# Key and query operand rows interleaved by term in a cross-attention kernel

## The chip, the cores and the metric

The kernel runs on one core of one Trainium2 chip. The metric is device time in microseconds (us); of several runs the median counts.

## The reference

Inputs are `x` (32 batches x 100 rows x 128) and a context (32 x 1444 x 128), all in 32-bit floats. The reference is a cross attention with 16 heads of 8 columns, followed by a mixture of experts:

```
q = layernorm(x) @ wq.T ; k = ctx @ wk.T ; v = ctx @ wv.T      # per batch, split into 16 heads of 8
x = x + softmax(q k^T / sqrt(8)) v @ wo.T + bo
x = x + moe(layernorm(x))        # moe: each row picks one of 8 experts by argmax of its logits,
                                 # layer norm, 128 -> 512, relu, 512 -> 128, plus the row itself
```

Per batch the scores are 16 heads x 100 queries x 1444 keys, and each score is a product over only 8 columns.

## The kernel before

**Scores in split precision.** Keys and queries are each cut into three bf16 parts (high, middle, low: `kparts`, `qparts`). `TERMS` lists the six pairs of parts whose products are summed, `(0,0) (0,1) (0,2) (1,0) (1,1) (2,0)`. Two heads are handled together, so a pair of heads has 16 rows a term and 6 x 16 = 96 rows in all (`ROWS`). One bf16 matmul of line 1049 contracts over these 96 rows: 128 keys by 200 columns (100 queries for each of the two heads; `qs` holds zeros where the head does not match). The operand tiles are `ks[par]` (96 rows x 8 head pairs x 1536 keys) and `qs[par]` (96 rows x 8 pairs x 200), two of each, for even and odd batches (`par`). Rows 16t to 16t+15 hold term t.

**How the operands get there.** A part sits in SBUF with one row for each of the 128 columns, and the operand tiles need 16 rows with the head pairs side by side. So the parts go through DRAM: `operands(kb, par, recycled)` on SyncE (SP) stores `kparts` to `k_dram` (line 411, after GpSimd's last key split, line 292), stores the three query parts to `q_dram` (line 414, after VectorE's query split, line 601), waits for both stores (lines 416 to 418), waits until the batch before the last has finished its scores from the same tiles (`sc_ps`, line 421), and then loads: six key loads, one a term, each of 16 rows x 8 pairs x 1444 keys (line 424), and three query loads (line 427). `q_dram` is laid out so that consecutive terms of the same key part are consecutive rows; `RUNS` lists them as (first term, number): (0, 3), (3, 2), (5, 1), which makes query loads of 48, 32 and 16 rows. After the operands, `context` (line 406) loads a later batch's context.

**The order of the work.** TensorE goes through 16 units a batch. In unit u of batch b it runs the score matmuls of unit u + 2 (so from unit 14 on those of the next batch), then the jobs that `SLOT` puts beside that unit, and then the value matmuls of unit u (`weigh`, line 1071). The jobs are written out by hand: value projections of the next batch in units 0 to 2 (`values`, line 1006), key projections two batches ahead in units 3 to 7 (`keys`, line 987), the output projection (line 1015), transposes, queries and routing after that. ScalarE takes the exponential of each unit's scores (line 498). The first score of a batch waits for all loads of its operands: `ks_loaded` and `qs_loaded` (lines 1040 and 1041). The first batch has a table of its own, `FIRST_SLOT`, because it also prepares batch 1.

**What SP does.** Its queue is one sequence: context of batch b + 3 once the value projections of unit 2 are done, then `operands(b + 2)`. Its operands are prepared during one batch and loaded before the end of the next.

After the last batch the routed rows, which GpSimd has scattered to DRAM by expert, are read back in tiles of 128 and go through the experts; that stage does not use `ks` or `qs`.

Of the kernel before, what the change touches and what calls it, by code (L numbers as in the profile page):

```python
# [26 lines left out]
B, N, D = 32, 100, 128  # L27
M = 1444
H, HD = 16, 8
# [11 lines left out]
HP = H // 2  # L41
# [2 lines left out]
UB = 3  # L44
TERMS = [(0, 0), (0, 1), (0, 2), (1, 0), (1, 1), (2, 0)]
ROWS = len(TERMS) * 2 * HD
RUNS = [(0, 3), (3, 2), (5, 1)]
AHEAD = 2
PSLOTS = 4
THRESHOLD = 60.0  # L50
# [31 lines left out]
def job(b, name, kind):  # L82

    at = FIRST_JOB[kind] + KINDS[kind].index(name)
    if kind == "middle":
        return (b - 1) * len(JOBS) + at
    if kind == "again":
        return b * len(KINDS[kind]) + at
    return at
# [17 lines left out]
def build(nc, x, ctxT, wqT, wkT, wvT, woT, wox, sides, bo, centT, pack, w2, b2, ident, rank, headmask, lower, ids, first_row,  # L107
          prefix, tile_row, pad_row, out):
    with ExitStack() as stack:
# [3 lines left out]
        def sems(names):  # L113
            return [stack.enter_context(nc.semaphore(n)) for n in names.split()]
# [49 lines left out]
        class Carver:  # L164
# [21 lines left out]
        ks = [cut([ROWS, HP, MPAD], BF16) for _ in range(2)]  # L186
        qs = [cut([ROWS, HP, 2 * N], BF16) for _ in range(2)]
# [27 lines left out]
        QW = HP * 2 * N  # L215
        q_dram = [nc.dram_tensor(f"q_dram{i}", ((3 + HP - 1) * 2 * HD, QW), BF16).ap() for i in range(2)]
# [15 lines left out]
        ctx_loaded, ks_loaded, qs_loaded, row_stored = (  # L232
            sems(f"{n}0 {n}1") for n in ("ctx_loaded", "ks_loaded", "qs_loaded", "row_stored"))
# [149 lines left out]
        @block.sync  # L383
        def _(sp):
            def load(first, last):
                for name, dst, src in consts[first:last]:
                    sp.dma_start(dst, src).then_inc(loaded[name], 16)

            load(0, 1)
            sp.dma_start(ctx_s[0], ctxT[0]).then_inc(ctx_loaded[0], 16)  # L390
            load(1, 6)
            sp.dma_start(ctx_s[1], ctxT[1]).then_inc(ctx_loaded[1], 16)
            sp.wait_ge(pads_done, 6)
            sp.wait_ge(consts_ready, 4)

            more = q_dram[0].shape[0] - ROWS
            for p in range(2):
                sp.dma_start(q_dram[p][0:ROWS, :], qs[p].rearrange("r p n -> r (p n)")).then_inc(q_cleared, 16)
                sp.dma_start(q_dram[p][ROWS:, :], qs[p][0:more].rearrange("r p n -> r (p n)")).then_inc(q_cleared, 16)
            load(6, len(consts) - 3)  # L400
            sp.wait_ge(q_cleared, 4 * 16)

            def context(kb, par, jobs_done):

                sp.wait_ge(aux_ps, jobs_done)
                sp.dma_start(ctx_s[par], ctxT[bass.ds(kb, 1)].squeeze(0)).then_inc(ctx_loaded[par], 16)

            def operands(kb, par, recycled):

                sp.wait_ge(k_split, (kb + 1) * KC)  # L410
                sp.dma_start(k_dram[par].rearrange("t d m -> d t m"), kparts).then_inc(k_stored, 16)
                sp.wait_ge(q_split, kb + 1)
                for t in range(3):
                    sp.dma_start(bass.AP(q_dram[par].tensor, t * 2 * HD * QW, [[HD * QW + N, H], [QW, HD], [1, N]]),  # L414
                                 qparts[:, t, :]).then_inc(q_stored[t], 16)
                sp.wait_ge(k_stored, (kb + 1) * 16)
                for t in range(3):
                    sp.wait_ge(q_stored[t], (kb + 1) * 16)
                if recycled:

                    sp.wait_ge(sc_ps, (kb + 1) * UNITS)
                for t, (part, _) in enumerate(TERMS):
                    src = k_dram[par][part].rearrange("(p r) m -> r p m", p=HP)
                    sp.dma_start(ks[par][2 * t * HD:2 * (t + 1) * HD, :, 0:M], src).then_inc(ks_loaded[par], 16)  # L424

                for t0, n in RUNS:
                    sp.dma_start(qs[par][t0 * 2 * HD:(t0 + n) * 2 * HD],  # L427
                                 bass.AP(q_dram[par].tensor, 0, [[QW, n * 2 * HD], [2 * HD * QW + 2 * N, HP], [1, 2 * N]]))\
                        .then_inc(qs_loaded[par], 16)

            operands(0, 0, False)
            context(2, 0, job(0, "V2", "before") + 1)
            load(len(consts) - 3, len(consts) - 2)
            operands(1, 1, False)
            context(3, 1, job(0, "V2", "first") + 1)
            operands(2, 0, True)

            load(len(consts) - 2, len(consts))
            with sp.Fori(0, B // 2 - 2) as i:
                for p in range(2):  # L440
                    b = i * 2 + (p + 1)
                    context(b + 3, p, job(b, "V2", "middle") + 1)
                    operands(b + 2, 1 - p, True)
            operands(B - 1, 1, True)

            def store_pads(count):

                sp.wait_ge(pad_ready, count)
                for e in range(E):
                    row = sp.value_load(t_pad[0:1, e:e + 1], min_val=e * REGION, max_val=(e + 1) * REGION - PADS * P)  # L450
                    sp.dma_start(y_dram[bass.ds(row, PADS * P), :].rearrange("(a p) w -> p a w", p=P),
                                 pad_s[:, :].unsqueeze(1).to_broadcast([P, PADS, ROW])).then_inc(pads_stored, 16)

            store_pads(1)
            sp.wait_ge(flag_ready, 1)
            unbounded = sp.value_load(flag[0:1, 0:1], min_val=0, max_val=1)
            with sp.If(unbounded):

                sp.wait_ge(r_norm, B)
                sp.dma_start(x_s[:, :, :], x.rearrange("b n d -> n b d")).then_inc(g_x, 16)  # L460
                with sp.Fori(0, B) as b:

                    sp.wait_ge(g_v_ps, b + 1)
                    sp.dma_start(g_ctx, ctxT[b]).then_inc(g_ctx_loaded, 16)
                store_pads(2)
                sp.wait_ge(pads_stored, 2 * E * 16)

            def tile(k, j, reused):


                if reused is not None:

                    sp.wait_ge(out_stored[j % OB], reused)
                row = sp.value_load(table[0:1, 1, bass.ds(k, 1)], min_val=0, max_val=E * REGION)
                sp.dma_start(y_t[j], y_dram[bass.ds(row, P), :]).then_inc(y_loaded[j], 16)
                if reused is None or j % 2 == 0:
                    expert = sp.value_load(table[0:1, 0, bass.ds(k, 1)], min_val=0, max_val=E - 1)
                    sp.dma_start(w_t[j], pack[bass.ds(expert, 1)].squeeze(0)).then_inc(w_loaded[j], 16)


            sp.wait_ge(t_ready, 2)
            sp.wait_ge(rows_done, 1)
            for j in range(TB):
                tile(j, j, None)
            with sp.Fori(0, TILES // TB - 1) as i:
                for j in range(TB):
                    tile(i * TB + (TB + j), j, (i * (TB // OB) + j // OB) * 16 + 16)
# [492 lines left out]
        def _(pe):  # L980
# [56 lines left out]
            def scores(b, half, par, u, fresh):  # L1037

                if u == 0:
                    pe.wait_ge(ks_loaded[par], (half + 1) * len(TERMS) * 16)  # L1040
                    pe.wait_ge(qs_loaded[par], (half + 1) * len(RUNS) * 16)
                if not fresh:

                    pe.wait_ge(exp_done, b * UNITS + u - 1)
                for k in range(UB):
                    t, quad = divmod(UB * u + k, 4)
                    for i in range(2):
                        p = 2 * quad + i
                        last = nc.tensor.matmul(ps[:, UB * (u % 2) + k, i * 2 * N:(i + 1) * 2 * N],  # L1049
                                                ks[par][:, p, t * P:(t + 1) * P], qs[par][:, p, :],  # L1050
                                                start=True, stop=True)
                last.then_inc(sc_ps, 1)
# [25 lines left out]
            def batch(b, half, par, kind):  # L1078
# [41 lines left out]
                for u in range(UNITS):  # L1120
                    v = u + AHEAD
                    if v < UNITS:
                        scores(b, half, par, v, False)
                    elif not last:
                        scores(b + 1, other_half, other, v - UNITS, False)
                    beside(u)
                    weigh(b, par, u, last and v >= UNITS)
                    beside(u + 0.5)
# [32 lines left out]
            with pe.If(unbounded):  # L1161
                pe.wait_ge(loaded["wo"], 16)
                with pe.Fori(0, B // 2) as i:
                    for par in range(2):
# [40 lines left out]
                        n = job(b, "O", "again")  # L1205
# [113 lines left out]
```

## Time and profile before

| | us |
|---|---|
| median of 3 runs | 1088.76 (1085.46 to 1093.87) |
| the profiled execution | 1088.29 |
| its span | 1086.3 |
| TensorE matmul busy | 960.8 (88%), 11171 instructions |
| VectorE busy | 664.0 (61%) |
| ScalarE busy | 632.6 (58%) |
| GpSimd busy | 272.7 (25%) |
| mean granted TensorE clock | 0.948 |
| SP's transfer queue, share of the 16 transfer engines | 87.3% |

The span runs from the first to the last instruction; the 2.0 us between it and the profiled execution's time lie outside. Busy time of TensorE's matmuls is modelled from starts and is not a measure of how near the engine is to its peak. A granted clock of 1.00 is full speed.

### The profile page before, as it was taken

Reading aid. Unit: us, or ns where it says so; the run is one execution under the profiler, and the core shown is the slowest. Engines: PE = TensorE matmul, PEld = TensorE weight load, DVE = VectorE, ACT = ScalarE, POOL = GpSimd, SP = SyncE. Lnnn points to the kernel's source line nnn. Section 1 sums busy time; section 2 is a strip of 40 time slices with the busy share of each in tenths; the row PEclk is TensorE's granted clock in tenths of the full one; section 3 lists DMA queues with packets and bytes.
Section 4 is the critical chain, followed back from the end, with each engine's and each line's share of the span. In section 5 each row is a group of like instructions: output and inputs, shape, how many; then the busy total and the mean of one; then the engine's idle time right before and its main releaser. Section 6 shows DMA issues by size and latency. Waiting matters only on the chain.

```text
span 1086.3 us, 31101 instructions
## 1 busy us (share of the span) xinstructions
PE 960.8 (88%) x11171; PEld 610.6 (56%) x11172; DVE 664.0 (61%) x1794; ACT 632.6 (58%) x642; POOL 272.7 (25%) x462
## 2 busy tenths in 40 slices
PE   4386899999999999999999999999999999863994
PEld 2154555555556565565565556555655666533983
DVE  5064567777777777777676677667775777433331
ACT  0143566666666666666566666666665666650552
POOL 2020222222222222222222222222222222111664
PEclk8597899999999999999999999999998999995998
DMA  6968999999999999999999999999999999752771
GB/s 192 149 116 148 233 158 167 166 166 164 147 155 169 149 154 162 162 164 163 161 161 162 164 164 163 162 164 163 165 164 161 161 162 147 88 121 72 220 199 46
DMA packets 106576, 169.89 MB, mean 156 GB/s; under 512 B 48034, under 2 KB 59501, under 8 KB 106412
## 3 DMA queue, kind: packets, MB, share of 16 engines
q1 hardware_dynamic: 101676, 161.16, 87.3%
q0 software_dynamic: 3136, 5.08, 1.6%
q10 hardware_dynamic: 1728, 3.18, 1.0%
q8 instruction: 22, 0.36, 0.2%
q14 instruction: 14, 0.11, 0.0%
HBM read 122.18 MB, written 47.65 MB: 156 GB/s over the span
## 4 chain that ended last, share of the span: by engine, by line
PE 42%; DMA 34%; SPq 8%; DVE 6%; issue 5%; POOL 3%; ACT 1%; DVEq 0%; POOLq 0%; ACTq 0%
DMA arena<-q_dram 24%; PE ps L1049 14%; PE ps L1071 14%; DMA q_dram<-qparts 7%; PE ps L1006 5%; PE ps L987 4%; SPq L424 3%; DMA arena<-k_dram 2%; POOL out_x L372 1%; SPq L427 1%; SPq L414 1%; PE ps L1015 1%; PE ps L1240 1%; PE ps L1226 1%; POOL r_rstd L306 1%
## 5 line engine op out<-in xcount | busy, mean ns | idle before, releaser
L498 ACT ACTIVATE arena<-ps 128x1200 f32<-128x1200 f32 x512 | 594.4, 1172 | 370.8 <-PE ps L1049 370.5
L1049 PE MATMUL ps<-arena 96*128 96x200 bf16 x3072 | 358.4, 254 | 59.2 <-DMA arena<-q_dram 43.5
L1071 PE MATMUL ps<-arena 128*17 128x200 f32 x6144 | 365.5, 340 | 2.2 <-issue 2.1
L1049 PEld LDWEIGHTS ps<-arena 96*128 96x128 bf16 x3072 | 246.0, 100 | 194.3 <-issue 112.7
L1071 PEld LDWEIGHTS ps<-arena 128*17 128x17 f32 x6144 | 128.8, 96 | 159.8 <-issue 119.6
L292 POOL TENSOR_TENSOR arena<-arena 128x482 bf16<-128x482 f32 (+1 forms) x96 | 99.6, 1037 | 439.6 <-DVE arena L618 439.6
L1006 PE MATMUL ps<-wv_s,arena 128*128 128x128 f32 (+1 forms) x768 | 110.6, 285 | 0.0
L987 PE MATMUL ps<-arena,wk_s 128*128 128x482 f32 (+1 forms) x192 | 98.8, 599 | 5.9 <-DMA arena<-in_ctxT 5.9
L626 DVE COPY arena<-ps 128x512 f32<-128x512 f32 (+1 forms) x96 | 62.1, 647 | 68.4 <-PE ps L1006 68.4
L613 DVE CAST arena<-ps 128x482 bf16<-128x482 f32 (+1 forms) x96 | 63.2, 659 | 55.4 <-issue 27.7
L1006 PEld LDWEIGHTS ps<-wv_s,arena 128*128 128x128 f32 (+1 forms) x768 | 94.5, 192 | 3.9
L528 ACT ACTIVATE arena<-ps,arena 128x128 f32<-128x128 f32 x128 | 36.9, 368 | 63.2 <-PE ps L1226 60.8
L323 POOL DMA_INDIRECT y_dram<-row,slot_i x32 | 34.0, 1062 | 131.3 <-DVE slot_i L719 127.6
L615 DVE TENSOR_TENSOR arena<-ps,arena 128x482 f32<-128x482 f32 (+1 forms) x96 | 63.3, 659 | 3.3
L619 DVE TENSOR_REDUCE kmax<-arena 128x482 bf16 (+3 forms) x96 | 62.2, 647 | 0.0
L658 DVE RECIPROCAL arena<-arena 128x200 f32<-128x200 f32 x32 | 44.3, 1385 | 0.1
L618 DVE CAST arena<-arena 128x482 bf16<-128x482 f32 (+1 forms) x96 | 39.6, 412 | 3.3
L1226 PE MATMUL ps<-arena 128*128 128x128 f32 x256 | 37.1, 291 | 2.9 <-DVE arena L946 2.7
L372 POOL DMA_INDIRECT out_x<-arena x32 | 31.7, 990 | 27.5 <-POOL arena L369 26.7
L1240 PE MATMUL ps<-w_s,arena 128*128 x256 | 36.2, 287 | 2.3 <-ACT arena L528 2.1
L1226 PEld LDWEIGHTS ps<-arena 128*128 128x128 f32 x256 | 33.5, 204 | 4.3 <-DVE arena L946 4.1
L1240 PEld LDWEIGHTS ps<-w_s,arena 128*128 128x128 f32 x256 | 32.7, 200 | 4.0 <-issue 3.8
(108 smaller groups left out, 675.2 us busy)
## 6 DMA issues: line engine op xcount, KB each, us to landing
arena<-k_dram SPq DMA_DIRECT2D x192, 361.0 KB, 12.1
k_dram<-arena SPq DMA_DIRECT2D x32, 1083.0 KB
arena<-in_ctxT SPq DMA_DIRECT2D x32, 722.0 KB, 19.4
arena<-in_pack SPq DMA_DIRECT2D x20, 259.0 KB, 2.8
arena<-q_dram SPq DMA_DIRECT2D x32, 150.0 KB, 19.0
arena<-y_dram SPq DMA_DIRECT2D x32, 128.5 KB, 2.4
arena<-q_dram SPq DMA_DIRECT2D x32, 100.0 KB, 18.9
arena<-in_pack ACTq DMA_DIRECT2D x12, 259.0 KB, 3.6
```

Source lines behind the costliest of these rows:

```text
L292: nc.gpsimd.tensor_tensor(kparts[:, 2, m0:m0 + mn], krest[j][:, 0:mn], kparts[:, 1, m0:m0 + mn], ALU.subtract).then_inc(k_split, 1)
L498: nc.scalar.activation(probs[u % PSLOTS], ps[:, r:r + UB, 0:4 * N], ACT.Exp, scale=SCALE)\
L613: nc.vector.tensor_copy(kparts[:, 0, m0:m0 + mn], kp).then_inc(k_steps, 1)
L615: nc.vector.tensor_tensor(krest[j][:, 0:mn], kp, kparts[:, 0, m0:m0 + mn], ALU.subtract)\
L619: nc.vector.tensor_reduce(kmax[:, j, bass.ds(kb, 1)], kparts[:, 0, m0:m0 + mn], AX.X, ALU.max, apply_absolute_value=True).then_inc(kmax_do ...
L626: ins = nc.vector.tensor_copy(va[par][:, t0:t0 + whole, :, 0:VW - 1], ps[:, bank, 0:whole * D].rearrange("m (t p d) -> m t p d", t=whole, ...
L987: nc.tensor.matmul(ps[:, bank, 0:mn], wk_s[:, :], ctx_s[par][:, m0:m0 + mn], start=True, stop=True)\
L1006: last = nc.tensor.matmul(ps[0:mn, bank, k * D:(k + 1) * D], ctx_s[par][:, t * P:t * P + mn], wv_s[:, :], start=True, stop=True)
L1049: last = nc.tensor.matmul(ps[:, UB * (u % 2) + k, i * 2 * N:(i + 1) * 2 * N], ks[par][:, p, t * P:(t + 1) * P], qs[par][:, p, :], start=Tr ...
L1071: ins = nc.tensor.matmul(ps[q:q + VW, O_BANK, c:c + 2 * N], va[par][:, t, p, :], probs[at % PSLOTS][:, k // 2, (k % 2) * 2 * N:(k % 2 + 1) ...
L1226: ins = nc.tensor.matmul(ps[:, HIDDEN[j % 2] + c // 2, (c % 2) * P:(c % 2 + 1) * P], w[:, c * P:(c + 1) * P], f_x[j % 2], start=True, stop ...
L1240: last = nc.tensor.matmul(o, f_h[j % 2][:, c, :], w[:, c * D:(c + 1) * D], start=(c == 0), stop=(c == FC - 1))
```

## The change

The rows of the six terms are interleaved: term t now occupies rows t, t + 6, ..., t + 90 of `ks` and `qs`, instead of rows 16t to 16t + 15. A key load still carries one term, in 16 rows. A query load now carries one term too, so there are six of them instead of three, and the count that the scores wait for follows. Each row of `ks` still meets the same row of `qs`; the matmuls and their order are unchanged.

```diff
-RUNS = [(0, 3), (3, 2), (5, 1)]
 ...
                 for t, (part, _) in enumerate(TERMS):
                     src = k_dram[par][part].rearrange("(p r) m -> r p m", p=HP)
-                    sp.dma_start(ks[par][2 * t * HD:2 * (t + 1) * HD, :, 0:M], src).then_inc(ks_loaded[par], 16)
-
-                for t0, n in RUNS:
-                    sp.dma_start(qs[par][t0 * 2 * HD:(t0 + n) * 2 * HD],
-                                 bass.AP(q_dram[par].tensor, 0, [[QW, n * 2 * HD], [2 * HD * QW + 2 * N, HP], [1, 2 * N]]))\
-                        .then_inc(qs_loaded[par], 16)
+                    sp.dma_start(ks[par][t:ROWS:len(TERMS), :, 0:M], src)\
+                        .then_inc(ks_loaded[par], 16)
+
+                for t, (_, part) in enumerate(TERMS):
+                    sp.dma_start(qs[par][t:ROWS:len(TERMS)],
+                                 bass.AP(q_dram[par].tensor, part * 2 * HD * QW,
+                                         [[QW, 2 * HD], [2 * HD * QW + 2 * N, HP], [1, 2 * N]])).then_inc(qs_loaded[par], 16)
 ...
-                    pe.wait_ge(qs_loaded[par], (half + 1) * len(RUNS) * 16)
+                    pe.wait_ge(qs_loaded[par], (half + 1) * len(TERMS) * 16)
```

## Rows read from the trace of the kernel before

**Rows 1.** Page, part 4: chain that ended last, by engine and by line.

```profile
PE 42%; DMA 34%; SPq 8%; DVE 6%; issue 5%; POOL 3%; ACT 1%; DVEq 0%; POOLq 0%; ACTq 0%
DMA arena<-q_dram 24%; PE ps L1049 14%; PE ps L1071 14%; DMA q_dram<-qparts 7%; PE ps L1006 5%; PE ps L987 4%; SPq L424 3%; DMA arena<-k_dram 2%; POOL out_x L372 1%; SPq L427 1%; SPq L414 1%; PE ps L1015 1%; PE ps L1240 1%; PE ps L1226 1%; POOL r_rstd L306 1%
```

**Rows 2.** Waits: who waited for whom; us in total, times, longest us.

```profile
PE ps L1049 <- DMA arena<-q_dram: 43.5, 23, 23.4
...
SPq L411 <- POOL arena L292: 321.6, 31, 29.9
```

**Rows 3.** Page, part 6: DMA issues, count, KB each, median us to landing.

```profile
arena<-k_dram SPq DMA_DIRECT2D x192, 361.0 KB, 12.1
...
arena<-q_dram SPq DMA_DIRECT2D x32, 150.0 KB, 19.0
```

**Rows 4.** Stretches: busy by engine (instructions), then granted clock, DMA share, GB/s.

```profile
494.00:496.00 2.00, 2.00 (x32) 1.40 (x32) 0.97 (x6) 1.73 (x2) 0.02 (x1) 1.00 1.04 399
504.00:519.00 15.00, 14.92 (x192) 8.49 (x186) 11.98 (x30) 10.40 (x10) 5.16 (x9) 1.00 1.08 115
...
522.00:524.00 2.00, 2.00 (x26) 1.27 (x22) 0.72 (x5) 1.44 (x2) 0.00 (x0) 0.71 1.03 396
524.00:526.00 2.00, 2.00 (x23) 1.14 (x12) 0.57 (x1) 0.84 (x1) 1.06 (x1) 0.50 0.62 194
866.20:921.04 54.84, 54.19 (x666) 33.18 (x666) 39.73 (x107) 37.16 (x32) 13.96 (x25) 1.00 0.96 155
```

**Rows 5.** Line 424, first and sixth key load of one batch: issue, us to landing.

```profile
L424 SPq DMA_DIRECT2D arena<-k_dram x1: 318/318/318, 498.1 to 498.1; - x1
...
DMA to landing us min/median/max: 5.4/5.4/5.4
...
L424 SPq DMA_DIRECT2D arena<-k_dram x1: 430/430/430, 500.3 to 500.3; - x1
...
DMA to landing us min/median/max: 19.0/19.0/19.0
```

**Rows 6.** Line 427, second and third query load of that batch.

```profile
L427 SPq DMA_DIRECT2D arena<-q_dram x2: 511/534/557, 501.3 to 501.9; - x2
...
DMA to landing us min/median/max: 19.1/19.2/19.4
```

**Rows 7.** Timeline of SP's issues, that batch: start, us, what.

```profile
498.07 2.69 SPq L424 DMA_DIRECT2D arena<-k_dram  x6
500.80 1.65 SPq L427 DMA_DIRECT2D arena<-q_dram  x3
```

**Rows 8.** Timeline of SP's issues, key loads of the first two batches.

```profile
22.56 2.71 SPq L424 DMA_DIRECT2D arena<-k_dram  x6
...
67.44 3.38 SPq L424 DMA_DIRECT2D arena<-k_dram  x6
```

**Rows 9.** Timeline of TensorE, first two batches; in brackets the idle time before.

```profile
45.30 2.16 PE L1049 MATMUL ps<-arena 96*128 96x200 bf16 x12 [23.37 <-DMA arena<-q_dram]
...
77.89 1.07 PE L987 MATMUL ps<-arena,wk_s 128*128 128x480 f32 x2
89.66 1.16 PE L1049 MATMUL ps<-arena 96*128 96x200 bf16 x6 [10.69 <-issue]
...
95.78 1.27 PE L1006 MATMUL ps<-wv_s,arena 128*128 128x128 f32 x8
```

**Rows 10.** Timeline of TensorE, scores and value projections of later batches.

```profile
492.68 0.69 PE L1049 MATMUL ps<-arena 96*128 96x200 bf16 x6 [1.07 <-DMA arena<-q_dram]
...
496.07 1.08 PE L1006 MATMUL ps<-wv_s,arena 128*128 128x128 f32 x8
...
866.03 1.08 PE L1006 MATMUL ps<-wv_s,arena 128*128 128x128 f32 x8
...
920.87 1.08 PE L1006 MATMUL ps<-wv_s,arena 128*128 128x128 f32 x8
```

## The prediction

> **What bounds the kernel now.** I read the chain of waits first. A quarter of the span on it is transfers that bring operands back from DRAM, and the line after them is the score matmuls [rows 1]. The list of waits names the same pair: TensorE's score matmuls waited 23 times for the query transfers, 43.5 us in all, one of these 23.4 us long [rows 2]. That is 20.1 us over 22 waits apart from the first; the waits are short, but they come in nearly every batch.
>
> Next the transfers themselves. Six key loads and three query loads per batch go out on SP's queue [rows 3]. In one batch the first key load is issued at 498.1 and lands 5.4 us later, at 503.5; the sixth is issued at 500.3 and lands 19.0 us later, at 519.3 [rows 5]. They land one behind another, (519.3 - 503.5) / 5 = 3.16 us apart. One load is 16 x 8 x 2888 = 369,664 bytes, so this is 117 GB/s, and the table by stretch shows the same: 115 GB/s over fifteen microseconds with the transfer engines fully busy [rows 4]. The first load's 5.4 us less one step leaves 2.2 us that are fixed. The query loads land last at 501.9 + 19.1 = 521.0 [rows 6], 1.7 us behind the keys. From the first issue to the last landing it is 22.9 us here and 45.30 - 22.56 = 22.74 at the start [rows 8, 9]; call that time X. The stage with the key store and the context load of the same queue moves 399 GB/s [rows 4], so neither the queue, nor DRAM, nor runs of 2888 bytes hold the key loads to 117. What sets them apart is that each touches only sixteen neighbouring partitions.
>
> Last, what a batch costs when no operand is late. Near the end the value projections that open a batch (line 1006) start at 866.03 and, two batches on, at 920.87 [rows 10]: 27.42 us a batch, with TensorE busy for 54.19 of 54.84 us at full clock [rows 4]. The 27 batches from 95.78 [rows 9] to 866.03 took 28.53 us each. After a long wait the granted clock falls to 0.50, the lower of its two levels, for some microseconds [rows 4], and that is part of the excess.
>
> **The change part by part.** The key loads stay six in number and equal in bytes and runs; only the rows they write change, from 16t to 16t+15 to t, t+6, ..., t+90. The matmuls contract over the same 96 rows in another order, at no cost in time: shapes and counts are the same, and nothing else reads these tiles. The three query loads of 48, 32 and 16 rows become six of 16 rows with the same 768 runs of 400 bytes. The wait before the scores counts 96 instead of 48; no new wait is made.
>
> Issue: three query issues take 1.65 us, so three more take 1.65 us more on SP [rows 7]. Behind them on that queue stands the context issue, which is needed a batch later, and then SP's wait for the key split, 321.6 us over 31 times [rows 2], some 10 us each. That wait hides it; with no cover it would be 1.65 us a batch.
>
> X afterwards: no row shows a sixteen-row load that is spread. From below it is bounded by issue: 2.69 us for six key loads, 3.3 for six query loads, and 2.2 fixed, 8.2 us [rows 7]. From above it is bounded by no change, 22.7 us, and above that by a rival below. At the 399 GB/s of the stage that uses all partitions [rows 4], the 2.218 MB of keys take 5.6 us; with 1.7 for the queries and 2.2 fixed that is 9.5. I take **X = 10 us**, nearest to this row, since the bytes, queue and run length are those of the key store and only 96 rows in place of 128 are covered.
>
> The Trainium skill's SBUF — State Buffer, section Door 1: The DMA port swizzle, says that a partition's number picks one of 16 ports, and that a range of sixteen partitions reaches four of them and was measured at 104 GB/s; the 117 GB/s here agrees within 13%. By its table the spread rows of one load reach 13 or 14 ports, and the six loads put at most eight rows on one port: 8 x 23,104 bytes at its 27.2 GB/s is an estimate of 6.8 us, X about 10.7, and the time would come out 0.7 us above mine.
>
> **The sum**, on the profiled execution (1088.29 us, span 1086.3; the median of the runs, 1088.76, is 0.5 above):
> - First scores: 22.56 + 10 = 32.56 instead of 45.30, 12.7 us saved [rows 8, 9].
> - First batch: from its first scores to where TensorE is ready for the next batch's is 77.89 + 1.07 - 45.30 = 33.66 us [rows 9]. Its second set of loads is issued 67.44 - 45.30 = 22.14 us after the first scores [rows 8], lands 32.1 after, and so the 10.69 us wait at 89.66 is gone. The way from there to the batch's value projections is 6.12 us at the low clock [rows 9] and 496.07 - 492.68 = 3.39 without the fall [rows 10]. Value projections of batch 1: 32.56 + 33.66 + 3.39 = 69.6, 26.2 us earlier than 95.78.
> - The loop: 27 x 27.42 = 740.3 us instead of 770.25, 29.9 us saved. X need fall only by about 1.1 us for this, the excess of 28.53 over 27.42. The context and key store then start earlier, so the next loads do too, with some 12 us to spare; late next is TensorE itself.
> - From 866.03 to the end: 220.27 us unchanged, since the late batches do not wait for operands and the expert stage does not use these tiles.
>
> Span 69.6 + 740.3 + 220.3 = 1030.2, and 2.0 outside it: **1032 us**, 56 less than now.
>
> **Rivals.**
> *The small query loads run one after another.* If each of the three added loads costs its own fixed 2.2 us, X is 10 + 6.6 = 16.6. First scores at 39.2, the second set lands at 77.9 where TensorE is ready at 72.8, the clock falls again (6.12): value projections at 84.0, and the end at 84.0 + 740.3 + 220.3 + 2.0 = 1047. For it: each load is now 50 KB. Against it: today's three land within a microsecond [rows 6]. With X = 18, a spread that helps only a little, it is 1049. DMA: Bandwidth & Descriptors of the Trainium skill, Rules for kernel authors, speaks for this one: coalesce, since under 64 KB a transfer is mostly overhead.
> *It makes no difference.* The reading of the key rows in DRAM is what is slow; spacing changes neither, and the time stays 1088. Against it: 399 GB/s on the same buffer's store.
> *Slower: sixteen partitions a load are the limit, wherever they lie.* Each row would then take at most 117 / 16 = 7.3 GB/s. The key loads keep 3.16 us, while the queries lose their 48- and 32-row loads: 307 KB at 117 GB/s are 2.6 us instead of 1.7, 0.9 more on a path that already decides each batch. Two sets at the start and 27 in the loop make 26 us: 1114. It decides once the key loads land no less than 3.16 us apart. For it: nothing in this trace separates port from partition, as every key load is sixteen neighbours. Against it: the stage with the context load gets 399 / 16 = 25 GB/s from each transfer engine, with 128 rows for 16 engines; at 7.3 a row each engine would have to write several rows at once.
>
> **How the numbers follow.** The forecast has 0.76, the serial queries or a small spread 0.09, no difference 0.08, slower 0.07. About 1% (1078 to 1099) is what a measurement of this kernel can tell from no change. The first two cases are faster by more: 0.85; same 0.08; slower 0.07. The range starts at 1022: X of 8.2, and the loop at TensorE's busy 54.19 / 2 = 27.1 us a batch, 8.7 us less. It ends at 1056: X of 18, with a batch 0.25 us longer than in the late stretch. Outside lie the last two rivals, 0.15.
>
> **What would show it.** Key loads landing under 1.5 us apart and the stretch with them near 300 GB/s; first scores near 33; no wait of TensorE for operands after the first; 27.4 us a batch; granted clock without its falls to 0.50 in the loop; the transfer engines idle for a third of each batch or more. The forecast is wrong if the landing step stays near 3, or if a batch stays over 28 us though operands land early, which would mean that another wait takes their place.

## The result, and the profile after

The changed kernel takes 1045.47 us (median of 4 runs, 1043.66 to 1047.16) against 1088.74 for the kernel before beside it: a ratio of 0.960 [0.956, 0.964]. In a later comparison (experiment 9) it took 1043.28, 0.955 [0.953, 0.957]. The forecast was 1032. The gain is there, 13 us smaller than forecast, and it lies where it was looked for, at the start and in the loop. The profiled execution took 1043.66 us with a span of 1041.5, against the 1030.2 of the sum.

First the page of the changed kernel: the row of SP's queue (packets, MB, share of the engines' time) and the chain that ended last, by engine.

```profile
q1 hardware_dynamic: 103212, 161.16, 60.1%
...
PE 71%; DVE 11%; issue 5%; POOL 5%; DMA 3%; SPq 2%; DVEq 1%; POOLq 0%; ACT 0%
```

The transfers' share of the chain falls from 34% [rows 1] to 3%, and TensorE's rises from 42% to 71%: the bound has moved from the operands to the matmuls. The share of time that the packets of SP's queue took fell from 87.3% to 60.1% with the same bytes.

Next the waits of the score matmuls (us in total, times, longest) and the two operand loads (count, KB each, median us to landing):

```profile
PE ps L1049 <- DMA arena<-q_dram: 14.5, 1, 14.5
...
arena<-k_dram SPq DMA_DIRECT2D x192, 361.0 KB, 7.1
...
arena<-q_dram SPq DMA_DIRECT2D x192, 50.0 KB, 7.9
```

In this list TensorE now waits for the query transfers once, 14.5 us, at the start; it was 23 times and 43.5 us [rows 2]. The key loads land after 7.1 us in the median instead of 12.1, the query loads after 7.9 instead of 19.0 [rows 3].

One batch's loads, line 423 (all six of the keys) and 427 (the last two of the queries): ns of an issue, first and last issue, and under each the times to landing:

```profile
L423 SPq DMA_DIRECT2D arena<-k_dram x6: 584/596/817, 487.1 to 490.3; - x6
...
DMA to landing us min/median/max: 4.3/7.1/9.9
...
L427 SPq DMA_DIRECT2D arena<-q_dram x2: 599/600/600, 493.9 to 494.6; - x2
...
DMA to landing us min/median/max: 7.1/7.2/7.2
```

The first key load has the shortest time to landing and the sixth the longest: they land at 487.1 + 4.3 = 491.4 and 490.3 + 9.9 = 500.2, so they land (500.2 - 491.4) / 5 = 1.76 us apart, where it was 3.16 [rows 5]. That is 369,664 / 1.76 = 210 GB/s, and the stretch shows it (busy by engine, then granted clock, transfer share, GB/s):

```profile
494.00:500.00 6.00, 6.00 (x68) 2.99 (x71) 5.38 (x10) 3.97 (x4) 1.03 (x1) 1.00 1.10 214
...
817.90:872.73 54.83, 54.18 (x666) 33.15 (x665) 39.68 (x107) 37.17 (x33) 13.93 (x25) 1.00 0.60 153
```

214 GB/s with the transfer engines still full, against 115 before and against the 399 that I took as the model [rows 4]. Over two whole late batches (second row) the transfer engines were busy 0.60 of the time, which was 0.96 [rows 4].

Timeline of TensorE (start, us; in brackets the idle time before), the rows that answer to [rows 9, 10]:

```profile
36.92 2.16 PE L1049 MATMUL ps<-arena 96*128 96x200 bf16 x12 [14.53 <-DMA arena<-q_dram]
...
70.63 1.07 PE L987 MATMUL ps<-arena,wk_s 128*128 128x480 f32 x2
73.56 0.68 PE L1049 MATMUL ps<-arena 96*128 96x200 bf16 x6 [1.86 <-issue]
...
77.30 1.08 PE L1006 MATMUL ps<-wv_s,arena 128*128 128x128 f32 x8
...
817.90 1.08 PE L1006 MATMUL ps<-wv_s,arena 128*128 128x128 f32 x8
...
872.73 1.08 PE L1006 MATMUL ps<-wv_s,arena 128*128 128x128 f32 x8
```

and of SP's issues, the key and query loads of batch 0 and the key loads of batch 1:

```profile
22.62 3.83 SPq L423 DMA_DIRECT2D arena<-k_dram  x6
26.49 4.05 SPq L427 DMA_DIRECT2D arena<-q_dram  x6
...
59.10 4.33 SPq L423 DMA_DIRECT2D arena<-k_dram  x6
```

These rows give the balance by stages (us):

| stage | before | forecast | after |
|---|---|---|---|
| first scores start | 45.30 | 32.56 | 36.92 |
| value projections of batch 1 start | 95.78 | 69.6 | 77.30 |
| from there 27 batches on | 770.25 | 740.3 | 740.60 |
| from there to the end of the span | 220.27 | 220.27 | 223.60 |
| span | 1086.3 | 1030.2 | 1041.5 |

18.48 us came from the start and 29.65 from the loop, and 3.33 were given back at the end: 44.8 together. Of the 11.3 us by which the sum was too low, 7.7 lie before batch 1, 0.3 in the loop, 3.3 in the tail. This split is of one execution: another one of the same kernel (experiment 9) has it otherwise, as is said under why the prediction was right.

### The profile page after: what moved, and what is told of

The parts are those of the page before. It is cut to its first block, busy times and chain, and to the rows that moved or that the text cites. A ratio compares the mean times of both kernels' runs of the same rounds, so it can differ in the third digit from the quotient of the medians.

```text
span 1041.5 us, 31197 instructions
## 1 busy us (share of the span) xinstructions
PE 954.1 (92%) x11171; PEld 605.4 (58%) x11172; DVE 663.9 (64%) x1794; ACT 632.8 (61%) x642; POOL 272.5 (26%) x462
## 3 DMA queue, kind: packets, MB, share of 16 engines
q1 hardware_dynamic: 103212, 161.16, 60.1%
## 4 chain that ended last, share of the span: by engine, by line
PE 71%; DVE 11%; issue 5%; POOL 5%; DMA 3%; SPq 2%; DVEq 1%; POOLq 0%; ACT 0%
PE ps L1071 24%; PE ps L1049 24%; PE ps L1006 9%; PE ps L987 8%; POOL out_x L371 2%; PE ps L1015 2%; POOL r_rstd L305 2%; POOL arena L368 1%; DVE y_s L683 1%; PE ps L1033 1%; PE ps L1022 1%; PE ps L1027 1%; DVE y_stats L686 1%; DVE qmax L596 1%; DVE qparts L597 1%
## 5 line engine op out<-in xcount | busy, mean ns | idle before, releaser
L1049 PE MATMUL ps<-arena 96*128 96x200 bf16 x3072 | 355.1, 252 | 16.7 <-DMA arena<-q_dram 14.5
L528 ACT ACTIVATE arena<-ps,arena 128x128 f32<-128x128 f32 x128 | 36.9, 368 | 65.3 <-PE ps L1226 63.2
L987 PEld LDWEIGHTS ps<-arena,wk_s 128*128 128x128 f32 x192 | 30.2, 197 | 8.3 <-issue 7.8
```

What stands on the lines that cost most here:

```text
L987: nc.tensor.matmul(ps[:, bank, 0:mn], wk_s[:, :], ctx_s[par][:, m0:m0 + mn], start=True, stop=True)\
```

## The experiments

Four questions: do six small query loads cost anything; what sets the 1.76 us between landings; is the forecast's claim on the loop right, that X need fall by only 1.1 us; and what of the start can still be had. Each kernel was timed beside the kernel before on its chip, and the ratio is to that. Short diffs show the core of each edit.

**1. Six query loads, neighbouring rows** (the split alone, in the kernel before).

```
-for t0, n in RUNS:                     # 3 loads of 48, 32, 16 rows
-    sp.dma_start(qs[par][t0*2*HD:(t0+n)*2*HD], ...)
+for t, (_, part) in enumerate(TERMS):  # 6 loads of 16 rows
+    sp.dma_start(qs[par][2*t*HD:2*(t+1)*HD], ...)
```

> The kernel before with only the query loads cut from three into six, in neighbouring rows; the key loads as before. Theory P (the rows of a load share a few ports, and neighbours share most): key loads still land 3.16 us apart. If the six sixteen-row query loads run at the key loads' 117 GB/s behind them, they take 2.6 us instead of 1.7 and the time is 1114 us. Rival H (the queries slip into gaps that the slowest transfer engine of each key load leaves): their last landing stays within 1.7 us of the last key load, and the time is 1088 to 1092.

Measured: 1092.69 against 1091.86, ratio 1.000 [0.997, 1.003]. Issues of the keys and the first scores:

```profile
22.33 2.82 SPq L423 DMA_DIRECT2D arena<-k_dram  x6
...
44.15 2.16 PE L1048 MATMUL ps<-arena 96*128 96x200 bf16 x12 [21.86 <-DMA arena<-q_dram]
```

X is 44.15 - 22.33 = 21.8, no longer than the 22.7 of three query loads. So the split costs nothing, and the first rival, small loads one after another, falls: no added load costs its own 2.2 us. The 1114 us that were expected if six small loads run at the keys' 117 GB/s did not come, and this price of the rival on the slower side falls with them. The whole gain is the spacing.

**2 to 4. Other spacings.** Rows two, seven and eight apart; the same loads, bytes and issues. Seven and eight leave rows in between unwritten, and GpSimd zeroes them once at the start; the score matmuls then contract over 111 and 126 rows.

```
-ks[par][t:ROWS:len(TERMS), :, 0:M]
+ks[par][term_rows(t), :, 0:M]
+# two:   first = t // 2 * 2 * 2*HD + t % 2; slice(first, first + 15*2 + 1, 2)
+# seven: slice(t, t + 15*7 + 1, 7)    ROWS = 111
+# eight: slice(t, t + 15*8 + 1, 8)    ROWS = 126
```

> The changed kernel with rows two apart instead of six: terms in pairs, each load over 32 partitions. Theory P, by the port table: two rows on each of eight ports in every load, 23.1 KB x 2 at 27.2 GB/s is an estimate of 1.7 us a load; the changed kernel measured 1.8, so the same to 0.2, and the same time within 4 us. Rival D (distance itself helps, so nearer rows help less): a landing step clearly between 1.8 and 3.16, near 2.5, first scores 4 us later than in the changed kernel. Rival R (1.8 us is what reading from DRAM takes, once neighbours are apart): 1.8 as well.

> The changed kernel with rows seven apart, over 111 partitions, the spare rows zeroed once at the start and contracted too. Theory P: by the port table a load still has ports with two rows, but other rows share in the next load, and the engines that were not held go ahead; an estimate from the table is 6.8 us for all six key loads instead of 8.5 for six apart, so the six land over 1 us sooner than in the changed kernel (10.7 us less the fixed 2.2 there), first scores near 34 to 35 instead of 36.9, time 2 to 4 us less. Rival R: landing step 1.8 and the time unchanged. Rival D: slightly faster than six apart.

> Rows eight apart, over 126 partitions, spare rows zeroed as in the run with seven. Theory P: eight apart meets only eight ports, two rows on each in every load, as two apart does; 1.7 us a load by the table, so no better than six apart and slower than seven: key loads in 10.2 us or a little more. Rival D: the widest spacing is the fastest of all. Rival R: 1.8 us, as six and seven apart.

Measured: two apart 1044.9, 0.956 [0.953, 0.958]; seven apart 1046.82, 0.958 [0.956, 0.960]; eight apart 1047.05, 0.959 [0.956, 0.962]. The six key loads of one batch, as above, two, seven and eight apart:

```profile
L431 SPq DMA_DIRECT2D arena<-k_dram x6: 590/596/867, 491.2 to 494.4; - x6
...
DMA to landing us min/median/max: 4.2/7.1/9.9
```

```profile
L436 SPq DMA_DIRECT2D arena<-k_dram x6: 577/596/933, 464.4 to 467.6; - x6
...
DMA to landing us min/median/max: 3.6/6.0/7.7
```

```profile
L436 SPq DMA_DIRECT2D arena<-k_dram x6: 555/596/739, 462.9 to 466.1; - x6
...
DMA to landing us min/median/max: 4.1/7.3/10.0
```

The steps between landings are (504.3 - 495.4) / 5 = 1.78 us two apart, (475.3 - 468.0) / 5 = 1.46 seven apart, and (476.1 - 467.0) / 5 = 1.82 eight apart. So the distance between rows is not what counts: two apart is as good as six, eight is worse than seven. All four read the same rows of DRAM in the same order, so the reading alone does not set the step either. The time hardly follows at all, because the loop waits for operands in none of the three; the 2 to 4 us that were expected of seven apart did not come. Seven apart gained 1.5 us of X at the start (12.8 instead of 14.3) and lost it again: its first key load went out 4 us later (27.08 instead of 22.62), because the clearing transfer of 111 rows in place of 96 delayed the loads of constants ahead of it (experiments 9 to 11). More rows alone do not do this: eight apart cleared 126 rows, and its first key load went out at 22.92.

The Trainium skill's SBUF — State Buffer, section Door 1: The DMA port swizzle, gives an order for this. By its table, sixteen neighbours put four rows on each of four ports; rows two or eight apart put two on each of eight; rows six apart reach 13 or 14 ports with two at most; rows seven apart share ports too, but other ones from load to load. If a load ends with its fullest port, that is an estimate of 3.4 us for neighbours and 1.7 for two, six and eight at the page's 27.2 GB/s. The steps of 3.16, 1.76, 1.78 and 1.82 us agree within 8%. The 1.46 of seven apart lies below the 1.7 that two rows on a port would give it too; that its loads overlap on different ports would explain it, but no run here shows a port itself.

**5. Keys to all 128 partitions.** Each key load writes the same bytes to 128 rows, contiguous in DRAM, at unused places of the tile. The scores are left out of the computation (zero scale in the exponential).

```
-sp.dma_start(ks[par][t:ROWS:len(TERMS), :, 0:M], src)
+sp.dma_start(arena[0:P, at:at + M//2].bitcast(BF16), k_dram[par][part])
```

> Leaves the scores out: every key load carries the same 128 runs of 2888 bytes, but to all 128 partitions of a scratch layout in the same tile (zeroed at the start), and the exponential has scale 0, so that values stay finite. Theory P (what is left of 1.8 us a load is rows sharing a port): with one port to each transfer engine a load takes about 0.93 us, the 399 GB/s of the key store. Rival R (1.8 us, 205 GB/s, is what reading these runs from DRAM allows): 1.8 us as six apart.

Measured: one execution, 1040.84 us. Key loads of one batch, the first, and the fifth and sixth:

```profile
L429 SPq DMA_DIRECT2D arena<-k_dram x1: 325/325/325, 459.2 to 459.2; - x1
...
DMA to landing us min/median/max: 2.9/2.9/2.9
...
L429 SPq DMA_DIRECT2D arena<-k_dram x2: 432/445/458, 461.0 to 461.5; - x2
...
DMA to landing us min/median/max: 6.5/7.7/8.9
```

The first lands at 462.1 and the fifth at 467.5, (467.5 - 462.1) / 4 = 1.35 us apart; the sixth lands only 2.9 us later, at 470.4, while query loads already land. Counted from the first to the sixth, as for the spacings above, the step is (470.4 - 462.1) / 5 = 1.66, which is no shorter than the 1.46 of seven apart; over the 32 batches of this trace it is 1.5 in the median. X at the start is 36.91 - 25.77 = 11.1 us, against 14.3 six apart. Neither expectation came whole: X is shorter, so the 1.8 of rival R is no floor, but the six loads take longer than six times 0.93 us, the 369,664 bytes at 399 GB/s. Even with every partition written, the model of my X was not reached. Why the sixth load lags is open. This run also changed which rows of DRAM a load reads one after another, so it is no test of the destination alone; that the reading does not hold six apart at 1.76 rests as much on seven apart.

**6. Only the first two terms spaced**, two apart; the other four on neighbours. A test of the claim on the loop.

```
+def term_rows(t):
+    return slice(t, t + 31, 2) if t < 2 else slice(2*t*HD, 2*(t+1)*HD)
```

> The changed kernel with only terms 0 and 1 apart (two apart over 32 partitions); the other four terms in neighbouring rows. The four land 3.1 us apart, the two 1.75: from first issue to scores 19.8 us instead of 22.7. The prediction's sum says that 1.1 us are enough to free the loop: 27.43 us a batch, first scores near 42.3, a wait of 8 us before batch 1, time 1053 to 1057. Rival (the loop gains in proportion to the loads): a third of the way, 1070 to 1075.

Measured: 1066.55, 0.982 [0.976, 0.987]. Keys of batch 0 and first scores; then value projections of batches 1 and 3, and 25 batches later; then the stretch between the last two:

```profile
22.37 3.31 SPq L431 DMA_DIRECT2D arena<-k_dram  x6
...
43.19 2.16 PE L1057 MATMUL ps<-arena 96*128 96x200 bf16 x12 [20.92 <-DMA arena<-q_dram]
...
93.55 1.08 PE L1014 MATMUL ps<-wv_s,arena 128*128 128x128 f32 x8
...
156.20 1.08 PE L1014 MATMUL ps<-wv_s,arena 128*128 128x128 f32 x8
...
841.74 1.08 PE L1014 MATMUL ps<-wv_s,arena 128*128 128x128 f32 x8
```

```profile
156.20:841.74 685.54, 676.53 (x8303) 414.56 (x8301) 496.29 (x1326) 464.25 (x401) 173.81 (x301) 1.00 0.90 166
```

X is 20.8, only 1.9 us less than before, and from batch 3 on a batch takes 685.54 / 25 = 27.42 us at full clock: the full rate of the loop with less than a quarter of the fall in X (8.4 us). That 1.1 us would do, as the forecast had it, is not shown; 1.9 do. The time missed its expectation, since batches 1 and 2 still waited (156.20 - 93.55 = 62.65 us for two, 54.84 without waits) until the loads had caught up. So the loop is bound by the matmuls once X is 1.9 us shorter, and what a still shorter X buys is the start alone.

**7 and 8. Key loads issued before the wait for the queries**, six apart and seven apart. SP waited for the stored queries of the batch before it issued the key loads, which don't need them.

```
-for t in range(3): sp.wait_ge(q_stored[t], ...)
 ... six key loads ...
+for t in range(3): sp.wait_ge(q_stored[t], ...)
 ... six query loads ...
```

> The changed kernel with SP's wait for the query stores moved behind the key loads, so that these wait for the key store alone. In the changed kernel the query store's last issue ends at 20.65 and the key loads begin at 22.62. If operands count only in the first two batches now: first key load near 20.7, first scores near 35, and the 1.86 us wait before batch 1 mostly gone; 2 to 3.5 us less than the changed kernel, 1042 to 1043. In the loop nothing: 27.43 us a batch. Rival: the query loads land no earlier, since the transfer engines finish the same bytes behind them: no difference.

> Seven apart and the query wait behind the key loads, together. If both hold: from the first key load near 20.7 it is 12.8 us to the scores (measured with seven apart), so first scores near 33.5, no wait before batch 1, time 1039 to 1041. If the start is held by something else (the constants' loads, which were late in the run with seven apart), 1044 to 1047.

Measured: 1039.68, 0.955 [0.952, 0.959], six apart; 1039.37, 0.955 [0.951, 0.959], seven apart. The start six apart, then seven apart:

```profile
20.45 3.83 SPq L421 DMA_DIRECT2D arena<-k_dram  x6
...
35.11 1.16 PE L1049 MATMUL ps<-arena 96*128 96x200 bf16 x6 [13.83 <-DMA arena<-q_dram]
```

```profile
24.77 3.83 SPq L434 DMA_DIRECT2D arena<-k_dram  x6
...
37.89 2.16 PE L1062 MATMUL ps<-arena 111*128 111x200 bf16 x12 [16.24 <-DMA arena<-q_dram]
```

The earlier issue moved the first scores from 36.92 to 35.11, as expected, but the wait before batch 1 did not go: it was 3.79 us. Seven apart the keys still went out 4 us later than six apart, as in experiment 3, so the first scores came at 37.89 and not near 33.5. That its time still fell into the expected 1039 to 1041 was luck, as the start behind that expectation did not come; what came was an earlier batch 1, with value projections from 75.77 (78.03 six apart). Six apart, 1039.68 lies below the expected 1042 to 1043, but its ratio is that of the changed kernel in experiment 9, so the next experiments time them on one chip.

**9 to 11. Side by side on one chip**: the changed kernel again, six apart with early keys again, and seven apart with early keys and the clearing transfer back at 96 rows.

```
-sp.dma_start(q_dram[p][0:ROWS, :], ...)       # 111 rows
+full = len(TERMS) * 2 * HD                    # 96 rows
+sp.dma_start(q_dram[p][0:full, :], ...)
```

> The changed kernel itself, beside the next two on one chip: 1043.5 to 1047 us, 27.43 us a batch, first scores near 37.

> The kernel with the query wait behind the key loads, once more beside the changed kernel: 4 to 6 us less than it, 1039 to 1041, if its first run was no accident of the chip; all of it before the third batch.

> Seven apart with the early key loads, and the zeroing of the query buffer in DRAM done in 96 rows instead of 111, since with 111 rows the constants' loads behind it were 4 us late in both runs with seven apart. If that held the start back: first key load near 20.5 instead of 24.8, first scores 13 us later, near 33.5, no wait before batch 1 beyond 2 us; 1035 to 1038 us. If not, 1039 as before.

Measured: 1043.28, 0.955 [0.953, 0.957]; 1041.19, 0.953 [0.951, 0.955]; 1039.83, 0.952 [0.950, 0.954]. The early issue alone is worth 2 us where 4 to 6 were expected, at the edge of what five executions of each resolve. Where these 2 us lie is not shown: the value projections of batch 1 start at 78.03 and 77.76 in the two traces with it, at 77.30 and 81.52 in the two of the changed kernel. My cause for the late seven was half right. SP, GpSimd and VectorE at the start of the third:

```profile
15.74 0.40 SPq L422 DMA_DIRECT2D k_dram<-arena  x1
...
22.56 1.86 SPq L425 DMA_DIRECT2D q_dram<-qparts  x3
...
24.52 3.83 SPq L435 DMA_DIRECT2D arena<-k_dram  x6
```

```profile
16.91 5.26 POOL L352 MEMSET arena<- 111x6144 f32 x1
...
18.40 3.84 DVE L614 CAST qparts<-qrest 128x100 bf16<-128x100 f32 x1
```

The key store goes out at 15.74, where with 111 rows in the clearing it was 20.19, so the 111 rows had delayed the constants; but the key loads stay at 24.52. They stand behind the three query stores on SP's queue, which go out at 22.56, and these wait for VectorE's query split: its cast took 3.84 us beside GpSimd's second zeroing and ended with it (22.24, 22.17).

**12. The second zeroing after the query split** (seven apart, early keys, clearing at 96 rows).

```
+pool.wait_ge(q_split, 1)
 nc.gpsimd.memset(arena[0:ROWS, KW:2*KW], 0.0).then_inc(spare, 1)
```

> The kernel of the last run with GpSimd's second zeroing (5.26 us from 16.91) put after VectorE's query split: there a 0.2 us cast of VectorE took 3.84 us and ended as the zeroing did, and the query stores and key loads behind it were 4 us late. If that held the start: first key load near 20.6 instead of 24.5, first scores 13.2 us later, near 34, no wait before batch 1, 1035 to 1037 us. If not, 1040 as before.

Measured: 1035.47 (1034.08 to 1037.07), 0.947 [0.945, 0.950], as expected, and the fastest version: the changed kernel has 0.955 [0.953, 0.957].

```profile
18.18 0.21 DVE L615 CAST qparts<-qrest 128x100 bf16<-128x100 f32 x1
...
18.75 5.22 POOL L353 MEMSET arena<- 111x6144 f32 x1 [2.02 <-DVE qparts L616]
...
20.69 3.83 SPq L436 DMA_DIRECT2D arena<-k_dram  x6
...
33.86 2.16 PE L1064 MATMUL ps<-arena 111*128 111x200 bf16 x12 [11.29 <-DMA arena<-q_dram]
...
67.50 0.68 PE L1064 MATMUL ps<-arena 111*128 111x200 bf16 x6 [1.65 <-issue]
```

The cast takes 0.21 us again, the key loads go out at 20.69, and X is 33.86 - 20.69 = 13.2. A wait of 1.65 us before batch 1 is left, where none was expected. The value projections of batch 1 start at 71.45, 5.9 us before the changed kernel's in its first trace (10.1 in experiment 9), and batch 28's at 811.87: (811.87 - 71.45) / 27 = 27.42 us a batch, as before. What the shorter steps of seven apart are worth, they are worth at the start.

## Why the prediction was right, and where it was too low

**What bounds the kernel: right.** The operands were late because sixteen neighbouring partitions take a load slowly. Spacing them cut the step from 3.16 to 1.76 us, and the 23 waits became one. Experiment 1 shows that the other part of the change, six query loads for three, does not do this.

**The loop: right, to 0.3 us.** 27 batches at 27.42 were forecast, 740.3; 740.60 came. Experiment 6 bears out the reason that was given, with 1.9 us in place of 1.1: that fall of X already gives 27.42.

**The step that failed: "I take X = 10 us, nearest to this row".** X came out at 36.92 - 22.62 = 14.3 us, between the bounds 8.2 and 22.7. The row I chose, 399 GB/s, is of a store and a load that cover all partitions with each transfer; a key load still covers only sixteen. The steps showed 210 GB/s in its place, and even the same bytes to all rows took X = 11.1 us. What sets the 1.76 us is open; no run isolates it. The other parts of X: the first key load lands after 4.3 us, where a step of 1.76 and the 2.2 fixed make 4.0, and the queries land 1.6 us behind the keys (1.7 forecast). With step 1.76 the sum for X is 6 x 1.76 + 2.2 + 1.7 = 14.5. With X = 14.3 in place of 10 and all else as forecast, the second set of loads lands at 36.9 + 22.1 + 14.3 = 73.3 where TensorE is ready at 70.5, and the prediction's own sum, with the slow way to the value projections that it has for a wait there, gives 1042 us. The size of X is thus some 10 of the 13 us by which the forecast was too low.

The estimate by the port table of the Trainium skill's SBUF — State Buffer, section Door 1: The DMA port swizzle, 6.8 us for the six loads, was too low in the same way. It counts the fullest port over all six loads, which would hold if they overlapped freely, and six steps of 1.76 are 10.6 us.

What that cost in the profiled execution: the first scores came 4.36 us later than forecast, and the second set of loads, issued at 59.10, was again some 14.4 us under way, so TensorE waited 1.86 us at 73.56 where I had no wait. The other 1.47 of the 7.7 are 1.12 in batch 0 itself, 71.70 - 36.92 = 34.78 us against 33.66, and 0.35 on the way to the value projections. In batch 0 the granted clock was down at 0.56 between 56 and 60 us, some 19 us behind the first scores, where the kernel before had 0.82 at the same place. Kernel before, then changed kernel, then the changed kernel in experiment 9:

```profile
64.00:68.00 4.00, 4.00 (x41) 3.41 (x40) 0.87 (x2) 1.70 (x2) 0.00 (x0) 0.82 0.15 33
```

```profile
56.00:60.00 4.00, 4.00 (x32) 2.79 (x31) 0.69 (x1) 1.17 (x1) 0.00 (x0) 0.56 0.12 23
```

```profile
56.00:60.00 4.00, 4.00 (x50) 2.99 (x50) 1.61 (x4) 2.35 (x2) 0.00 (x0) 1.00 0.28 82
...
75.41 1.16 PE L1049 MATMUL ps<-arena 96*128 96x200 bf16 x6 [5.37 <-issue]
...
81.52 1.70 PE L1006 MATMUL ps<-wv_s,arena 128*128 128x128 f32 x8
```

There the clock stayed at 1.00 in this place and batch 0 was over sooner, but TensorE then waited 5.37 us for the second set, and the value projections of batch 1 came at 81.52, 11.9 us later than forecast. First scores (37.00) and loop (27.43 us a batch from batch 2 on) are as in the first trace. So the wait before batch 1, which I had at nothing, was 1.9 us in one trace and 5.4 in the other, and how much of the lost time shows as wait, as slow clock or as a longer batch 0 differs from execution to execution.

**Issue: the size was off, the cover held.** A spaced key load takes 0.60 us to issue instead of 0.43 and a spaced query load 0.60 instead of 0.51; I had counted them at the old price. The twelve take 3.83 + 4.05 = 7.9 us on SP instead of 6.0. In the loop SP's wait for the key split hides it.

**The tail: not the change.** I had 220.27 us unchanged and 223.60 came. The same wait of 2.1 us for `bound` stands in both kernels, at 929.59 before and at 881.45 after. Before, the clock stayed at 1.00 behind it; after, it fell. Kernel before, then changed kernel:

```profile
928.00:932.00 4.00, 2.41 (x38) 1.54 (x38) 1.59 (x6) 1.54 (x2) 0.00 (x0) 1.00 1.07 139
```

```profile
880.00:884.00 4.00, 2.55 (x32) 1.38 (x32) 1.46 (x6) 0.97 (x2) 0.00 (x0) 0.77 1.10 207
884.00:888.00 4.00, 4.00 (x37) 2.04 (x29) 0.46 (x3) 2.02 (x2) 0.00 (x0) 0.50 0.31 45
```

From the value projections of batch 30 to the end the profiled executions of the experiments took between 164.7 and 168.9 us, so 3 us of tail is within what one execution differs from another. The changed kernel itself took 219.5 us from the value projections of batch 28 to the end in experiment 9, where its first trace has 223.60.

**The rivals.** The time stands beside that of the first (1047), but not by its mechanism: the query loads were not serial (experiment 1), and its X of 16.6 was 2.3 too long. A smaller spread, the second half of that rival, is nearest in kind: the truth lay between X = 10 and X = 18. No difference and slower both fell with the step of 1.76. Of the signs I had named, three came true (27.4 us a batch, a granted clock of 1.00 in the loop, transfer engines idle for 40% of a late batch); the landing step under 1.5 us, 300 GB/s, first scores near 33 and no wait after the first did not, and these four are one error.

## What to carry to other kernels

Where a stage waits for transfers, work out how long they may take before it no longer waits; beyond that point a faster transfer is worth only what it saves at the start. A rate read from transfers that cover all partitions (399 GB/s here) was not the likely value for loads that write sixteen rows each, even when these were spread (210). Before a spacing is tuned, the first issue is worth a look: it moved by 4 us between these versions, more than the 1.1 to 1.5 us of X between six and seven apart.

## What was not expected of the hardware

- The step between landings of six 16-row loads of 369,664 bytes: 3.16 us on neighbours, 1.78 two apart, 1.76 six, 1.46 seven, 1.82 eight. When the bytes went to all 128 rows it was 1.66 in the batch shown, or 1.35 without the last load.
- Issuing a load to spaced rows took 0.60 us on SP instead of 0.43 to neighbours.
- GpSimd's zeroing of 111 x 6144 elements stretched VectorE's cast of 128 x 100 from 0.21 to 3.84 us. The cast started 1.5 us after the zeroing (18.40, 16.91) and ended with it (22.24, 22.17). The Trainium skill's SBUF — State Buffer, section Who interferes with whom, says that a cast in a two-port mode and a GpSimd instruction exclude each other and the one that comes second waits until the first is done. The trace agrees in that the cast ended 0.07 us after the zeroing; in which mode it ran no row shows.
- A clearing transfer of 111 rows in place of 96 delayed the loads behind it so far that the key store went out at 20.19 instead of 15.74. One of 126 rows did not: 16.01 in experiment 4.
- Behind the same wait of 2.1 us the granted clock stayed at 1.00 in one execution and was 0.77, then 0.50, in another.
